# Second stage of a four-layer graph network: the normalised row is written by ScalarE as a scale and a shift, and VectorE's order is changed around it

### What is the reference?

```python
def _layernorm(x, axis=-1, eps=1e-5):
    m = jnp.mean(x, axis=axis, keepdims=True)
    v = jnp.var(x, axis=axis, keepdims=True)
    return (x - m) / jnp.sqrt(v + eps)
...
x = _layernorm(x + relu(attention_0(x, adj) + b0))     # ends in the stage of the change
# second layer, its first product is in this stage:
H_ = jnp.einsum('nd,hde->hne', H, W)                   # H: 2708 x 512, W: 512 x 512 in all
out = jnp.einsum('nm,hme->hne', adj, H_) + b[:, None, :]
```

### Which lines change?

Where VectorE subtracted the mean and multiplied by the reciprocal deviation over the whole row, it now only forms one column, `-mean * rstd`, and signals `ln_shift`. ScalarE writes `xn` as `rstd * R + shift`. On ScalarE the write of tile j+1 stands ahead of the copy of the high part of tile j. On VectorE the order within tile j, after the moments, was: low part of tile j-1, `HL` of tile j-3, `xn` of tile j; it becomes: `HL` of tile j-3, the shift of tile j, low part of tile j-1. The split of the weight (tile 1) now follows the low part of tile 0. In the last stage, which had such a shift already, only the semaphore is renamed.

```diff
@@ -129,6 +129,7 @@
 
         r_half, r_full = sem("r_half"), sem("r_full")
         ln_stats, ln_mean, ln_var, ln_rstd, ln_done = (sem(f"ln_{k}") for k in ("stats", "mean", "var", "rstd", "done"))
+        ln_shift = sem("ln_shift")
         xn_stored = sems("xn_stored")
 
         def etp_view(n=P):
@@ -632,7 +633,8 @@
         at_in, hi_ready, lo_ready = sems("at_in"), sem("hi_ready"), sem("lo_ready")
         h_hi = sem("h_hi")
         with ExitStack() as ph:
-            R, xn, st, xin, _, bias, w_sb = norm_buffers(ph)
+            R, xn, _, xin, _, bias, w_sb = norm_buffers(ph)
+            st = [sb(ph, f"st{q}", [P, 11]) for q in (0, 1)]
             xth, xtl = ([sb(ph, f"{n_}{q}", [128, KT, P], F32R) for q in (0, 1)] for n_ in ("xth", "xtl"))
             wh, wl = (sb(ph, n_, [128, KT, D], F32R) for n_ in ("wh", "wl"))
             c_in, split_w, low_out = sem("e0_in"), sem("e0_w"), sem("e0_low")
@@ -678,21 +680,20 @@
                         dve.scalar_tensor_tensor(out=R[q][:, :], in0=R[q][:, :], scalar=0.0, in1=xin[q][:, :],
                                                  op0=ALU.max, op1=ALU.add).then_inc(r_full, 1)
                         ln_moments(dve, j, q, R, st)
+                        if j >= 3:
+                            h_out(j - 3)
+                        dve.wait_ge(ln_rstd, j + 1)
+                        dve.scalar_tensor_tensor(out=st[q][:, 10:11], in0=st[q][:, 6:7], scalar=-1.0, in1=st[q][:, 9:10],
+                                                 op0=ALU.mult, op1=ALU.mult).then_inc(ln_shift, 1)
+                        if j >= 1:
+                            turned_low(j - 1)
                         if j == 1:
                             dve.wait_ge(split_w, 1)
                             dve.tensor_tensor(wl[:, :, :], w_sb[:, :, :], wh[:, :, :].bitcast(FP32), ALU.subtract).then_inc(split_w, 1)
-                        if j >= 1:
-                            turned_low(j - 1)
-                        if j >= 3:
-                            h_out(j - 3)
                         if j == HT + 1:
                             dve.wait_ge(hi_ready, 1)
                             dve.tensor_tensor(lo_0[:, :, :], at_0[:, 0:HT, :], hi_0[:, :, :].bitcast(FP32), ALU.subtract)\
                                .then_inc(lo_ready, 1)
-                        dve.wait_ge(ln_rstd, j + 1)
-                        wait(dve, xn_stored[q], 16 * (j // 2))
-                        wait(dve, turned, T + j - 1)
-                        ln_write(dve, j, q, R, st, xn[q][:, :])
                     h_out(T - 3)
                     turned_low(T - 1)
                     for j in (T - 2, T - 1):
@@ -751,7 +752,18 @@
                             act.activation(xth[j % 2][:, :, r * Q:(r + 1) * Q], etp_view()[:, :, 0:Q], ACT.Copy)
                         act.activation(xth[j % 2][:, :, 0:Q], etp_view()[:, :, 0:Q], ACT.Copy).then_inc(turned_out, 1)
 
+                    def normed(j):
+                        q = j % 2
+                        act.wait_ge(ln_shift, j + 1)
+                        wait(act, xn_stored[q], 16 * (j // 2))
+                        wait(act, turned, T + j - 1)
+                        act.activation(xn[q][:, :], R[q][:, :], ACT.Identity, bias=st[q][:, 10:11], scale=st[q][:, 9:10])\
+                           .then_inc(ln_done, 1)
+
+                    normed(0)
                     for j in range(T):
+                        if j + 1 < T:
+                            normed(j + 1)
                         if j == T - 1:
                             three_times(j)
                         else:
...
```

More of the change, by code:

```diff
@@ L1920, in build @@
             out_stored = [sem(f"out_stored{k}") for k in range(NB)]
-            back, shift = sem("last_back"), sem("last_shift")
+            back = sem("last_back")
             BASE, NORMED = 3 * T, 2 * len(STRIPS)
@@ L2078, in _ @@
                             normed(t // 4 + 3, t % 4)
-                        act.wait_ge(shift, t + 1)
+                        act.wait_ge(ln_shift, T + t + 1)
                         if t >= NB:
@@ L2167, in shifted @@
                         dve.scalar_tensor_tensor(out=st[t][:, 10:11], in0=st[t][:, 6:7], scalar=-1.0, in1=st[t][:, 9:10],
-                                                 op0=ALU.mult, op1=ALU.mult).then_inc(shift, 1)
+                                                 op0=ALU.mult, op1=ALU.mult).then_inc(ln_shift, 1)
                     for c in (0, 1, 2):
```

### Where does the old version spend its time?

The page is one execution under the profiler, slowest core; times in us unless marked ns, Lnnn a source line. Parts: engine busy times, 40 slices in busy tenths (PEclk is TensorE's granted clock), DMA queues, the critical chain, the costliest instruction groups (busy, mean ns, idle before and its releaser), DMA issues. The chain is left out here.

```text
span 3157.8 us, 39998 instructions
## 1 busy us (share of the span) xinstructions
PE 2974.6 (94%) x15295; PEld 2191.8 (69%) x15295; DVE 2615.5 (83%) x3466; ACT 2006.4 (64%) x1907; POOL 252.6 (8%) x425
## 2 busy tenths in 40 slices
PE   6899999999988999996999996999999979999998
PEld 6533333333336788885788885888888867999996
DVE  6899999999968677776777756888888878899998
ACT  1599989999963222223444437888888855666665
POOL 0000000000006111110000011001001000000001
PEclk9999999999999999998999998999999989999999
DMA  7310110000004678778333326667767770889887
GB/s 270 111 69 27 69 43 17 17 9 17 9 27 152 248 290 302 286 277 304 110 114 114 114 84 260 262 242 271 268 241 271 269 267 21 302 319 314 314 312 259
DMA packets 164908, 573.98 MB, mean 182 GB/s; under 512 B 17963, under 2 KB 31491, under 8 KB 155376
## 3 DMA queue, kind: packets, MB, share of 16 engines
q1 hardware_dynamic: 138176, 463.35, 40.4%
q0 software_dynamic: 21024, 100.21, 8.6%
q10 hardware_dynamic: 5520, 7.87, 0.7%
HBM read 368.19 MB, written 203.17 MB: 181 GB/s over the span
## 5 line engine op out<-in xcount | busy, mean ns | idle before, releaser
L586 PE MATMUL bank<-dist,HA 128*65 128x512 f32 x1500 | 577.4, 542 | 0.0
L1661 PE MATMUL bank<-pt,HA 128*128 128x256 f32 (+1 forms) x1936 | 488.5, 372 | 0.0
L586 PEld LDWEIGHTS bank<-dist,HA 128*65 128x65 f32 x1500 | 205.9, 138 | 358.4 <-issue 332.6
L1561 DVE COPY pt<-bank 128x512 f32<-128x512 f32 (+1 forms) x440 | 264.0, 630 | 103.8 <-PE bank L1645 102.1
L1661 PEld LDWEIGHTS bank<-pt,HA 128*128 128x128 f32 x1936 | 321.5, 191 | 20.7
L550 ACT ACTIVATE dist<-dist 128x1408 f32<-128x1408 f32 (+1 forms) x250 | 323.6, 1322 | 3.1
L1645 PE MATMUL bank<-idt,XT 128*128 128x128 f32 x1694 | 263.8, 276 | 31.4 <-ACT pt L1508 16.0
L1645 PEld LDWEIGHTS bank<-idt,XT 128*128 128x128 f32 x1694 | 211.5, 142 | 86.3 <-ACT pt L1508 23.4
L586 PE MATMUL bank<-common,HA 128*65 128x512 f32 (+2 forms) x612 | 243.4, 547 | 8.2 <-ACT common L550 8.2
L541 ACT ACTIVATE dist<-dist,neg_t 128x1408 f32<-128x1408 f32 (+1 forms) x148 | 209.9, 1418 | 38.8 <-DVE dist L492 37.0
L1553 DVE CUSTOM_DVE_ANT_0 XT<-XT,shared 128x2708 f32<-128x2708 f32 x77 | 228.6, 2970 | 4.3 <-ACT XT L1496 3.4
(11 more groups left out here) (271 smaller groups left out, 6816.8 us busy)
## 6 DMA issues: line engine op xcount, KB each, us to landing
weights<-pt SPq DMA_DIRECT2D x220, 512.0 KB, 3.8
shared<-weights SPq DMA_DIRECT2D x88, 512.0 KB, 6.9
w<-weights SPq DMA_DIRECT2D x88, 512.0 KB, 6.7
at<-in_adj_tiles SPq DMA_DIRECT2D x22, 1408.0 KB, 7.7
rows<-in_adj_rows SPq DMA_DIRECT2D x22, 1408.0 KB, 7.1
HB<-in_adj_rows SPq DMA_DIRECT2D x44, 677.0 KB, 6.3
rows_low<-HB POOLq DMA_DIRECT2D x44, 677.0 KB, 3.3
shared<-rows_low POOLq DMA_DIRECT2D x22, 1354.0 KB, 7.8
```

The costliest lines, as they stand in the source:

```text
L586: mm = pe.matmul(sums_bank(hh, k)[0:FW, 0:hi - a * P], HA[0:P, m, (hp * 2 + hh) * FW:(hp * 2 + hh + 1) * FW], d[:, a * P:hi], start=(m == ...
L1561: dve.tensor_copy(dst, src).then_inc(kept_dve, 1)
L1661: t = pe.matmul(acc_t[n % 2][:, 0:rows_of(n)], HA[:, m, h * D3:(h + 1) * D3], pt[n % 2][:, m, :, :].rearrange("p r n -> p (r n)")[:, 0:row ...
```

### How fast was the old version?

| | |
|---|---|
| time, median of 3 executions | 3156.31 us (3154.5 to 3160.24) |
| the profiled execution, its time / its span | 3159.61 us / 3157.8 us |
| granted TensorE clock, mean of the span | 0.978 |
| TensorE busy, whole span | 2974.6 us (94%) |
| VectorE busy, whole span | 2615.5 us (83%) |
| ScalarE busy, whole span | 2006.4 us (64%) |
| GpSimd busy, whole span | 252.6 us (8%) |
| 960 to 1000 us: TensorE / VectorE busy | 37.37 / 37.43 us of 40 |
| 960 to 1000 us: ScalarE / GpSimd busy | 13.33 / 29.48 us of 40 |

### What happened to the run time?

Run time went up by 0.86%.

| | before | changed |
|---|---|---|
| time, median of 5 | 3156.31 us (3154.12 to 3160.24) | 3184.68 us (3179.97 to 3184.85) |
| ratio to before, 95% interval | | 1.0086 (1.0072 to 1.0100) |
| span of the profiled execution | 3157.8 us | 3183.0 us |
| first R of the stage to the next stage's first matmul | 941.3 to 1034.9: 93.6 us | 939.6 to 1058.3: 118.7 us |

The kernel became slower by 0.86%: 28.4 us by the medians. The profiled executions differ by less, since the one of the kernel before took 3159.61 us, 3.3 us above its median. In them the stage takes 25.1 us longer and the span 25.2 us, so nothing of the loss lies elsewhere.

What follows compares the result with a forecast made beforehand. VectorE was taken as the bound, 3.47 us per tile. About 19 tiles at 0.9 to 1.0 us more make 18, weight's split and last hand-over add 1 to 2: about +19, 3175 us, range 3167 to 3188.

Steps and rivals of the forecast that it cites:

- The main cause: VectorE's low part idles for two ScalarE operations in a row in each tile: about 4.5 us instead of 3.47.
- Terms of the sum: One tile from the variance's start: shift and hand-over to 1.06, xn and copy to 2.16, hand-over and low part to 2.80.
- The mis-sized term: Write of xn on ScalarE, taken like its 0.60 us copy, with starts about 0.5 apart.
- Tiles, head and tail: About 19 tiles at 0.9 to 1.0 us make 18; later weight's split and longer last hand-over add 1 to 2.
- a few tiles would absorb some: The first tiles and the 12th, which also wait for other work, absorb a little; no separate size.
- The way to the other side: ScalarE's two operations hidden, VectorE at 3.17 us, TensorE the bound: 0.2 us per tile less, 3152 us; faster 3%.
- The clock: TensorE, idle over a quarter of the stage, might be granted less clock: a larger loss, no size or chance given.

### Why was the prediction right?

It forecast 3175 us with a range of 3167 to 3188; the kernel took 3184.7, in the upper part of it: 28.4 us slower instead of 19. The mechanism was as forecast, one of its costs was taken too small, and the way by which it might have become faster was wrong. The steps:

**The main cause, which was forecast.** In the changed kernel VectorE's subtraction for the low part (`xtl`) of a tile stands behind the next tile's shift, the column `-mean * rstd`. It needs ScalarE's copy of the high part (`xth`), and that copy stands behind the write of xn, which needs the same shift. So VectorE sat idle in each tile until both ScalarE operations were done: 1.36 us before the low part, 21 times, 28.7 us in all. With ScalarE's two operations swapped and nothing else the kernel took 3160.8 us instead of 3184.7. With one more operation put in front of that copy it took 3194.6, and the wait was 1.88 us. Before the change the high part was ready 0.38 us before it was wanted.

**Terms of the sum.** The prediction built a tile of 4.5 us, against 3.47 before; it was 4.81. Counted from the variance's start: the shift done and handed over to ScalarE, forecast 1.06, measured 1.04; ScalarE's copy starting 1.56, measured 1.76; the low part starting 2.20, measured 2.37; the next R 2.80, measured 2.98. The mis-sized term is the write of xn on ScalarE, "taken like its 0.60 us copy, with starts about 0.5 apart". It took 0.81 us, with the next start after 0.72. The kernel before had a better row for it, in its last stage, where ScalarE already wrote a row with scale and shift out of columns, there from PSUM:
```profile
L2082 ACT ACTIVATE common<-bank,at x13: 763/777/778, 3128.3 to 3154.6; 128x512 f32<-128x512 f32 x13
```

That is 0.78 us, and with it, and with starts 0.09 us closer than the durations, the same sum gives an estimate of 4.7 us for a tile. The Trainium skill (ScalarE: Activation LUTs, section What ACT_TABLE_LOAD costs) gives 186 ns + 0.833 ns per element for an activation with immediate scale and bias and about 93 ns more for each operand read from a column, which is an estimate of 0.61 and 0.80 us for 512 columns, with an overlap of about 93 ns between neighbours. The traces agree: 0.613 us for a plain copy from SBUF (the operation that one run added), 0.814 us for xn, and starts 0.09 us closer than the durations.

The other 0.10 us of a tile was in no term: R, VectorE's first operation of a tile, took 0.77 us instead of 0.68. GpSimd's bias add was in its last quarter microsecond when R started. That is the small end of the effect that cost 14 us when VectorE's order was changed alone (3172.1 us, R at 1.39 us).

**Tiles, head and tail.** The prediction took about 19 tiles at 0.9 to 1.0 us, 18 us, and 1 to 2 for the later split of the weight and the last hand-over, 19 in all. Measured in the profiled executions: 22.2 for the 19 tiles, 2.9 for head and tail, 25.1 in all; how much of the 2.9 is the weight's split was not measured apart. The rest of the 28.4 us between the medians is that the profiled execution of the kernel before was 3.3 us slower than its median. The argument that a few tiles would absorb some was right: the 19 took 1.17 us more on average, the steady ones 1.34.

**The way to the other side.** The prediction named 3152 us if the two ScalarE operations were hidden, with TensorE's own work as the bound. They were hidden when ScalarE copied the high part first and wrote the next row after it, and that took 3160.8 us. This step was wrong: it overlooked GpSimd. Its chain of power, shift, write, bias add and store's issue has no gap and takes 3.66 us per tile there. It was as long as VectorE's 3.47 us already in the kernel before. From one power to the next took 3.46 us in the tile shown here, and the next power starts right behind the store's issue:
```profile
980.79 0.57 POOL L179 TENSOR_TENSOR st<-st,half 128x1 f32<-128x1 f32 x1
...
982.03 1.68 POOL L704 TENSOR_TENSOR R<-HB,bias 128x512 f32<-128x512 f32 x1 [0.67 <-DVE xn L174]
...
983.64 0.58 POOL L714 DMA_DIRECT2D x_after<-xn  x1
...
984.25 0.57 POOL L179 TENSOR_TENSOR st<-st,half 128x1 f32<-128x1 f32 x1
```

The prediction took VectorE for the one bound of the stage; there were two. With the write moved to ScalarE and both orders put back, the chain took 3.59 us and the kernel 3162.0.

**The clock.** A lower clock for a less busy TensorE was named as a risk. It did not come: the granted clock was 1.00 from 960 to 1000 us and 0.96 from 1000 to 1040, with TensorE busy for 28.4 and 28.5 of 40 us, against 0.96 and 37.37 from 960 to 1000 us before.

### What carries over to other kernels?

When work moves to another engine, write down that engine's new order beside the giver's and look for a pair that crosses: here "low part behind the shift" on one and "copy behind the write" on the other made both wait in turn. Without the second the first made no such wait (alone it cost 14 us in another way, by R behind the bias add). The second could not stand without the first: by the code, with VectorE's low part still ahead of the next shift, the two engines would wait for each other for ever (no such kernel was run). And before a saturated engine is relieved, sum the loops that run through the others: with the write on ScalarE and the orders as before, the kernel took 3162.0 us, since GpSimd's chain, already as long as VectorE's 3.47 us, grew to 3.59. For the cost of an operation, take a row of the same function with the same kinds of operands, not one of the same shape.

### What did the runs show of the hardware?

**A VectorE and a GpSimd operation that read two SBUF tensors each held each other up.** They are R and the bias add. Wherever the two overlapped in the tiles read here, one of them took longer. Where the add was held up, it took 1.68 us in the kernel before and 1.43 with ScalarE's order turned round (3160.8 us), and in both it ended 1.14 to 1.15 us after R. Where R was held up, the add took 1.27 to 1.31 us and R ended 0.54 to 0.56 us after it, in three kernels (the changed one, the one with VectorE's order alone, and that one with the add behind the store's issue): R took 0.77, 1.39 or 2.24 us, by how late the add ended. The subtractions that read PSUM and one SBUF tensor kept to 0.68 to 0.69 us throughout. The Trainium skill (SBUF — State Buffer, section Who interferes with whom) says that a VectorE instruction with two SBUF inputs contends with a GpSimd instruction that reads SBUF. These runs agree, with R at 0.68 us alone and at 1.39 behind the add.

**The start in the profile doesn't say who comes first.** With VectorE's order alone changed and GpSimd adding the bias behind the store's issue (3188.3 us), R started 0.39 us before the add and still ended 0.56 us after it, at 2.24 us; the add was queued right behind an issue that had begun before R. With the same issue before R and an add that was not released until R was done (3159.1 us), R took 0.68 us. And with ScalarE's order turned round, R started 0.39 us before the add too and took 0.68 us; there no issue stood right ahead of the add, and GpSimd was waiting for xn when R started. So the issue alone holds nothing up; that the add claimed its turn while it was still queued is the reading that fits all three, and was not tested further. The Trainium skill (SBUF — State Buffer, section SBUF: two separate sides) says that of such a pair the one that starts first gets the shared port pair for its whole instruction and the other fully blocks. Here the measurement differs: by the profile's starts R was first and lost.

**A scale and a shift out of columns cost ScalarE 0.20 us.** Same engine, same 128x512 from SBUF to SBUF: the plain copy took 0.61 us, xn 0.81. The function differs as well (Copy and Identity). From PSUM the copy of the high part took 0.60 us and the last stage's row with scale and shift 0.78, 0.18 more.
